# Attention and mixture of experts on one core: second batch's value chunks inside the steady attention run, another order of score products, router steps and dispatches

### Which function is being tuned?

```python
def attention(x, context):                        # 16 heads of 64
    xn = (x - mu) * rsqrt(var + EPS) * ln_gamma + ln_beta
    q = split_heads(xn @ W_q) * scale
    k, v = split_heads(split(context @ W_kv, 2))
    attn = softmax(einsum('bhid,bhjd->bhij', q, k))
    return join_heads(einsum('bhij,bhjd->bhid', attn, v)) @ W_out

def ffn(x):                                       # x is layer-normed
    probs = softmax(x @ Wg + bg)
    top_v, top_i = top_k(probs, 2)
    top_v = top_v / (top_v.sum(-1, keepdims=True) + 1e-06)
    for e in range(8):
        h = silu(x @ W1[e] + b1[e]) * (x @ W3[e] + b3[e])
        out = out + combine(top_v, top_i)[..., e:e + 1] * (h @ W2[e] + b2[e])

x = x + attention(layernorm(x), ctx)
x = x + ffn(layernorm(x))
```

### What was edited?

It changes the order of work, and moves some of it to other engines:

- The score products of the third and fourth tile are issued ahead of the last value outputs and of the transposes. The last two value outputs go through the rotating banks instead of banks 0 and 1.
- The second batch's three groups of value chunks are issued one each behind the first three attention tiles, not ahead of the first. The exponential of the second tile comes before the vo copies on ScalarE.
- The first router group's logits lie in the middle of the fifth tile's products with vo, its rank counts between the transposes of the seventh tile; the second group's follow.
- x + attention of the last two tiles is copied out by ScalarE and added by GpSimd, where VectorE added it.
- On VectorE own one-hots come ahead of the first row indices; in the second dispatch bases, ranks, tile hits and one-hots come ahead of the second gated product. The expert ids of the second dispatch are worked out on GpSimd in eight steps (VectorE had five). TensorE counts the last ranks inside the second up product and makes the row indices ahead of the second down product.
- At the end VectorE adds x2 to the second half of the output; before, TensorE added it by eight products with the identity and ScalarE copied the sum.

```diff
...
 out_row = sb("out_row", [P, NT], U32)
-ended = sb("ended", [1, NT - FULL, E])
+ended = sb("ended", [1, E, NT - FULL])
...
 EARLY_VO = 3
-stage += [("vo", i) for i in range(EARLY_VO)] + [("xnT", 2)] + [("vo", i) for i in range(EARLY_VO, len(vo_groups))]
+stage += [("xnT", 2)] + [("vo", i) for i in range(EARLY_VO)]
...
     stage += [("y", k) for k in pair if k not in Y_OWN]
+    if t + EARLY_VO < len(vo_groups):
+        stage += [("vo", t + EARLY_VO)]
...
-OWN = {("vT", 1): 3, ("vT", 2): 4, ("voT", 4): 0, ("voT", 5): 1}
+OWN = {("vT", 1): 3, ("vT", 2): 4}
...
-    sp.wait_ge(st_free, slot[("vo", len(vo_groups) - 1)] + 1)
+    sp.wait_ge(st_free, slot[("voT", len(h_groups) - 1)] + 1)
...
     for t in range(T):
-        if t >= LAG_T:
+        if LAG_T <= t < T - 1:
...
         elif t == 2:
-            pool.wait_ge(st_free, slot[("vo", len(vo_groups) - 1)] + 1)
+            pool.wait_ge(st_free, slot[("voT", len(h_groups) - 1)] + 1)
...
                       allow_small_or_imprecise_dtypes=True).then_inc(iota_n_ok, 1)
+    add_x(T - 1 - LAG_T)
...
+    def add_last(t):
+        pool.wait_ge(y_copied, t - FIRST + 1)
+        pool.wait_ge(x2_ok, t)
+        pool.tensor_tensor(x2[:, t, :], x_sb[:, t, :], y_out[:, t, :], ALU.add).then_inc(x2_ok, 1)
+    def other_experts():
+        pool.wait_ge(base_ok, 1)
+        pool.tensor_tensor(end_e[:, :], base[0:1, :], padded[0:1, :], ALU.add).then_inc(eid_p, 1)
+        pool.wait_ge(eid_p, 1)
+        pool.tensor_tensor(end_e[:, :], end_e[:, :], taken_e[0:1, :], ALU.add).then_inc(eid_p, 1)
+        pool.wait_ge(eid_p, 2)
+        pool.tensor_tensor(ended[:, :, :], iota_j[0:1, FULL:NT].rearrange("p (o j) -> p o j", o=1).broadcast_to([1, E, NT - FULL]),
+                           end_e[:, :].rearrange("p (e o) -> p e o", o=1).broadcast_to([1, E, NT - FULL]),
+                           ALU.subtract).then_inc(eid_p, 1)
+        pool.wait_ge(eid_p, 3)
+        pool.tensor_scalar(ended[:, :, :], ended[:, :, :], 0.0, None, ALU.is_ge).then_inc(eid_p, 1)
+        pool.wait_ge(eid_p, 4)
+        for k in range(3):
+            some = E >> (k + 1)
+            pool.tensor_tensor(ended[:, 0:some, :], ended[:, 0:some, :], ended[:, some:2 * some, :], ALU.add).then_inc(eid_p, 1)
+            pool.wait_ge(eid_p, 5 + k)
+        pool.tensor_scalar(eid[:, FULL:NT], ended[:, 0, :], float(E - 1), None, ALU.min).then_inc(eid_ok, 1)
     shift_logits(range(0, FIRST), G - 1, shift_ok)
+    for t in groups[2]:
+        add_last(t)
...
         if j == FULL:
-            last_powers()
+            other_experts()
         gather(j)
+    last_powers()
...
             exps(0)
+    exps(1)
...
-    for i, (b, g) in enumerate(vo_groups):
+    def empty_vo(i):
+        b, g = vo_groups[i]
...
         empty_chunks(("vo", i), g, vo[:, b])
-        if i == EARLY_VO - 1:
-            exps(1)
-            act.wait_ge(st_mm, slot[("xnT", 2)] + 1)
-            empty_xnT(2, stage_bank(("xnT", 2))).then_inc(st_free, 1)
-    def empty_pT(t):
+    act.wait_ge(st_mm, slot[("xnT", 2)] + 1)
+    empty_xnT(2, stage_bank(("xnT", 2))).then_inc(st_free, 1)
+    for i in range(EARLY_VO):
+        empty_vo(i)
+    def empty_pT(t, ahead_of=None, first=None):
         for i, g in enumerate(pt_groups):
+            if i == ahead_of:
+                first()
...
         empty_y(t)
+        if t + EARLY_VO < len(vo_groups):
+            empty_vo(t + EARLY_VO)
...
     exps(TB + LAG_T)
+    empty_x2T(0)
     empty_pT(TB + 1)
-    empty_x2T(0)
...
     normed(0)
-    empty_pT(TB + 2)
-    empty_x2T(1)
+    empty_pT(TB + 2, 1, lambda: empty_x2T(1))
...
     act.preload_act_table(ACT.Silu)
+    for t in groups[2]:
+        act.wait_ge(*((y_own, t - T + 4) if t in Y_OWN else (st_mm, slot[("y", t)] + 1)))
+        act.activation(y_out[:, t, :], y_bank(t), ACT.Copy).then_inc(y_copied, 1)
...
         act.activation(y_back[:, 0, t, :], y_back[:, 0, t, :], ACT.Copy, scale=gate_w[:, 0, t:t + 1]).then_inc(first_w, 1)
-    act.wait_ge(own_mm, 2)
-    act.activation(xn[:, TB:T, :], OWN_AT[1].rearrange("p (t d) -> p t d", d=P), ACT.Copy).then_inc(o_ok_2, 1)
...
                                ALU.is_equal))
-        dve.tensor_tensor(sel[:, g.start:g.stop, :], mask[:, g.start:g.stop, 0, :], mask[:, g.start:g.stop, 1, :],
-                          ALU.add).then_inc(sel_ok, 1)
+        with nc.allow_low_precision(reason="flags are zero or one"):
+            dve.tensor_reduce(sel[:, g.start:g.stop, :], mask[:, g.start:g.stop, :, :].rearrange("p t k e -> p t e k"),
+                              AX.X, ALU.add).then_inc(sel_ok, 1)
...
         link(dve.tensor_tensor(low_pad[:, :, 0:E], lower[:, :, :], over_pairs(padded[:, :], E), ALU.mult))
-        link(dve.tensor_reduce(base[:, :], low_pad[:, :, :], AX.X, ALU.add))
+        dve.tensor_reduce(base[:, :], low_pad[:, :, :], AX.X, ALU.add).then_inc(base_ok, 1)
+        dve.wait_ge(base_ok, 1)
...
                           ALU.mult).then_inc(hit_ok, 1)
-    def other_experts():
-        link(dve.tensor_tensor(end_e[:, :], base[0:1, :], padded[0:1, :], ALU.add))
-        link(dve.tensor_tensor(end_e[:, :], end_e[:, :], taken_e[0:1, :], ALU.add))
-        link(dve.tensor_tensor(ended[:, :, :], iota_j[0:1, FULL:NT].rearrange("p (j o) -> p j o", o=1).broadcast_to([1, NT - FULL, E]),
-                               end_e[:, :].rearrange("p (o e) -> p o e", o=1).broadcast_to([1, NT - FULL, E]), ALU.is_ge))
-        link(dve.tensor_reduce(eid_f[:, FULL:NT], ended[:, :, :], AX.X, ALU.add))
-        dve.tensor_scalar(eid[:, FULL:NT], eid_f[:, FULL:NT], float(E - 1), None, ALU.min).then_inc(eid_ok, 1)
...
     first_tiles()
+    first_one_hots()
+    load_expert(0)
...
     dve.tensor_scalar(idx[:, 0:FULL], FIRST_AT, row_base[:, 0:1], None, ALU.add).then_inc(idx_1_ok, 1)
-    first_one_hots()
-    add_direct(6)
-    add_direct(7)
+    late_stats(6)
+    late_stats(7)
     taken_blocks()
-    load_expert(0)
...
     gated(0)
-    other_bases()
-    other_experts()
...
     load_expert(2)
+    other_bases()
...
     blocks_of(2)
+    other_tiles()
+    one_hots(2)
+    gated(1)
...
     bias_down(0)
-    gated(1)
-    other_tiles()
-    one_hots(2)
...
     gated(2)
+    load_expert(3)
+    load_expert(4)
...
     dve.tensor_tensor(xn[:, 0:TB, :], xn[:, 0:TB, :], y_back[:, 1, 0:TB, :], ALU.add).then_inc(o_ok, 1)
+    dve.wait_ge(own_mm, 2)
+    dve.tensor_tensor(xn[:, TB:T, :], x2[:, TB:T, :], OWN_AT[1].rearrange("p (t d) -> p t d", d=P), ALU.add).then_inc(o_ok_2, 1)
...
             pe.wait_ge(s_sub, t - 1)
-        if t in (1, 2):
-            pe.wait_ge(st_free, slot[("vT", 2) if t == 1 else ("voT", 5)] + 1)
+        if t == 1:
+            pe.wait_ge(st_free, slot[("vT", 2)] + 1)
...
             pe.wait_ge(s_sub, T if bank_of[key] >= 3 else T - 1)
-        if key[0] == "vT" and key in OWN:
+        if key in OWN:
             emptied(OWN[key] + PB)
-        elif key in OWN:
-            pe.wait_ge(s_sub, 1)
...
     value_out(2)
+    score_mm(2)
     value_out(4)
-    score_mm(2)
+    score_mm(3)
...
         for t in range(T):
-            ins = pe.matmul(own_at(t), back_to[:, n, t * P:(t + 1) * P], y_sb[:, j % YR, :], start=(n == 0 and t == 0),
+            ins = pe.matmul(own_at(t), back_to[:, n, t * P:(t + 1) * P], y_sb[:, j % YR, :], start=(n == 0 and t % TB == 0),
...
-    for i in range(len(vo_groups)):
+    tokens_T(2, open_stage(("xnT", 2))).then_inc(st_mm, 1)
+    for i in range(EARLY_VO):
         value_chunks(i)
-        if i == EARLY_VO - 1:
-            for t in range(3, LEAD):
-                score_mm(t)
-            tokens_T(2, open_stage(("xnT", 2))).then_inc(st_mm, 1)
...
         bank = open_y(t)
-        if t == 0:
-            pe.wait_ge(st_free, slot[("vo", len(vo_groups) - 1)] + 1)
         attend(t, bank, range(CH))
+        if t + EARLY_VO < len(vo_groups):
+            value_chunks(t + EARLY_VO)
...
     tokens_x2T(0)
-    attend(TB, open_y(TB), range(CH))
+    bank = open_y(TB)
+    attend(TB, bank, range(CH // 2))
     logits(0)
+    attend(TB, bank, range(CH // 2, CH))
     attend(TB + 1, open_y(TB + 1), range(CH))
-    for i in range(len(pt_groups)):
-        prob_T(TB + 2, i)
+    prob_T(TB + 2, 0)
...
     tokens_x2T(1)
-    for i in range(len(pt_groups) - 1):
+    for i in range(1, len(pt_groups)):
+        prob_T(TB + 2, i)
+    logits(1)
+    for i in range(len(pt_groups)):
         prob_T(TB + 3, i)
-    logits(1)
-    prob_T(TB + 3, len(pt_groups) - 1)
...
     expert_xT(1)
-    count_ranks(2)
-    up(1)
+    up(1, lambda: count_ranks(2))
...
     expert_xT(4)
+    slot_rows(T * K, tile_hit, OTHER_AT, hit_ok, idx_mm)
...
     load_expert(4)
-    slot_rows(T * K, tile_hit, OTHER_AT, hit_ok, idx_mm)
...
     pe.wait_ge(xt_ok, NT)
-    for t in range(TB, T):
-        pe.matmul(own_at(t), ident[:, :], x2[:, t, :], start=(t == TB), stop=False, skip_group_check=True)
...
     pe.wait_ge(diag_ok, TB * K)
...
```

(3 more changed lines are left out.)

### Where does the old version spend its time?

How to read it: one execution, slowest core, us unless ns; L and a number is a source line. 1 busy time by engine, 2 the same in 40 slices (tenths; PEclk the granted TensorE clock), 3 DMA queues, 4 the chain that set the end, 5 groups by cost and what they waited for, 6 DMA issues and landing times.

```text
span 152.9 us, 4062 instructions
## 1 busy us (share of the span) xinstructions
PE 141.0 (92%) x1208; PEld 134.0 (88%) x1208; DVE 101.7 (66%) x313; ACT 77.3 (51%) x209; POOL 86.2 (56%) x106
## 2 busy tenths in 40 slices
PE   5998978889999999987988989999999999999991
PEld 5997857779998999986887889999999999999991
DVE  0529789969999996888686877347454364485441
ACT  3178483787464594940255223453675644634131
POOL 3542934395845787211785077777777777776000
PEclk9999999999999999999999999999999999999998
DMA  4999996140000002127967518987779776811343
GB/s 132 333 325 290 271 151 97 31 134 8 0 0 6 2 0 95 47 69 201 291 201 234 182 34 202 336 265 221 209 151 365 256 265 194 273 57 56 101 190 137
DMA packets 20013, 24.50 MB, mean 160 GB/s; under 512 B 3085, under 2 KB 11625, under 8 KB 19993
## 3 DMA queue, kind: packets, MB, share of 16 engines
q1 hardware_dynamic: 17952, 20.57, 47.3%
q0 software_dynamic: 1440, 2.82, 5.9%
q10 hardware_dynamic: 601, 0.87, 1.6%
HBM read 19.91 MB, written 4.33 MB: 159 GB/s over the span
## 4 chain that ended last, share of the span: by engine, by line
PE 76%; DVE 12%; ACT 5%; issue 2%; DMA 2%; DVEq 1%
PE psum L1407 23%; PE psum L1420 13%; PE psum L1469 9%; PE psum L1451 6%; PE psum L1176 3%; PE psum L1178 3%; PE psum L1177 3%; PE psum L1434 2%; DMA ctx_sb<-in_ctx_dram 2%; PE psum L1193 2%; ACT g_room L655 2%; PE psum L1210 1%; PE psum L1246 1%; DVE perm L935 1%; PE psum L1392 1%
## 5 line engine op out<-in xcount | busy, mean ns | idle before, releaser
L1407 PE MATMUL psum<-probT,w 128*128 128x128 f32 x368 | 45.2, 276 | 0.3 <-ACT probT L741 0.3
L1407 PEld LDWEIGHTS psum<-probT,w 128*128 128x128 f32 x368 | 43.0, 192 | 0.5 <-ACT probT L741 0.5
L752 ACT ACTIVATE prob<-psum,bias_col 128x128 f32<-128x128 f32 x92 | 26.3, 368 | 33.4 <-PE psum L1407 32.3
L1110 DVE SCALAR_TENSOR_TENSOR probT<-psum,bias_col,prob 128x128 f32<-128x128 f32 x92 | 26.1, 345 | 23.2 <-ACT prob L752 22.8
L585 POOL DMA_INDIRECT g_room<-xf_scratch,idx x22 | 22.1, 1003 | 17.6 <-DVE idx L1040 5.9
L1420 PE MATMUL psum<-w,probT 128*128 x184 | 24.6, 277 | 1.6 <-DVE probT L1110 1.6
L547 POOL TENSOR_TENSOR prob<-prob,rowsum 128x1232 f32<-128x1232 f32 x8 | 18.0, 2250 | 11.7 <-DVE rowsum L848 11.7
L1420 PEld LDWEIGHTS psum<-w,probT 128*128 128x128 f32 x184 | 22.4, 191 | 2.0 <-issue 2.0
L594 POOL DMA_INDIRECT y_scratch<-xnT,out_row x16 | 16.3, 1018 | 5.5 <-issue 4.0
L1469 PE MATMUL psum<-vo,probT 128*128 128x128 f32 (+1 forms) x160 | 19.3, 276 | 0.0
L1469 PEld LDWEIGHTS psum<-vo,probT 128*128 128x128 f32 (+1 forms) x160 | 18.5, 192 | 0.0
(11 more groups left out here) (181 smaller groups left out, 202.3 us busy)
## 6 DMA issues: line engine op xcount, KB each, us to landing
w<-in_L_ffn_W_dram SPq DMA_DIRECT2D x54, 256.0 KB, 5.4
early<-in_L_xattn_W_kv_dram SPq DMA_DIRECT2D x2, 512.0 KB, 5.9
y_scratch<-zero_rows SPq DMA_DIRECT2D x2, 512.0 KB, 8.7
x_sb<-in_x_dram SPq DMA_DIRECT2D x2, 256.0 KB, 4.8
early<-in_L_xattn_W_q_dram SPq DMA_DIRECT2D x1, 512.0 KB, 5.9
early<-in_L_xattn_W_out_dram SPq DMA_DIRECT2D x1, 512.0 KB, 8.3
early<-in_L_ffn_b_dram SPq DMA_DIRECT2D x1, 512.0 KB, 3.8
xf_scratch<-xf SPq DMA_DIRECT2D x2, 256.0 KB, 2.2
```

Of the source, the lines that this page charges most:

```text
L752: act.activation(silu[:, j % 2, c, :], psum[:, 2 * (j % 2), c * P:(c + 1) * P], ACT.Silu, bias=bias_col[:, 0, bass.ds(expert, 1), c]).then ...
L1110: dve.scalar_tensor_tensor(out=hT[:, j % 2, c, :], in0=psum[:, 2 * (j % 2) + 1, c * P:(c + 1) * P], scalar=bias_col[:, 1, bass.ds(expert[j ...
L1407: ins = pe.matmul(psum[:, 2 * (j % 2) + a, c * P:(c + 1) * P], w13[:, j % WR, a, c * P:(c + 1) * P], xt[:, j % XR, :], start=True, stop=True)
```

### How long did it take before?

| | us |
|---|---|
| median of three executions | 154.48 |
| lowest, highest | 154.41, 155.7 |
| the profiled execution | 154.62 |
| its span in the profile | 152.9 |
| TensorE matmuls busy | 141.0 (92%) |
| VectorE busy | 101.7 (66%) |
| ScalarE busy | 77.3 (51%) |
| GpSimd busy | 86.2 (56%) |

### What did the forecast say?

It took TensorE's bank hand-over stalls and the router's TensorE-to-VectorE chain of waits as bounds where the change acts; 1.8 + 0.6 + 1.1 + 0.8 = 4.3 us on one serial path gave 150.2 us, range 148.8 to 152.2.

### What happened to the run time?

The edit saved 1.3% of the run time.

The change makes the kernel 1.3% faster: ratio 0.987, 95% interval 0.984 to 0.990, median 153.13 us beside 155.01 us for the kernel before, timed with it. Timed again with the experiments it gave 0.9904 (0.987 to 0.994; 153.56 beside 155.08 us). The forecast was 150.2 us, range 148.8 to 152.2: the direction holds, but the gain is 1.5 to 1.9 us where 4.3 us were forecast.

What follows compares the result with a forecast made beforehand.

Steps and rivals of the forecast that it cites:

- attention 1.8: Start of attention: score products fill TensorE's first bank hand-over gap, value chunks move later; TensorE and VectorE gain 1.8 us.
- router 0.6: Router: counting ranks after the first of three transpose groups, not after all 1.09 us of transposes, saves about 0.6 us.
- second dispatch 1.1: Expert ids and additions off VectorE, tile hits before the second gated product: less TensorE starvation (0.75 and 0.88 us), 1.1 us.
- end 0.8: Final additions: TensorE's eight matmuls adding x2 (0.89 us) go, VectorE's addition replaces a 0.60 us copy; worth 0.8 us.
- The claim on the expert run: Expert tiles between second dispatch and end: the run is bound by TensorE and only shifts, so earlier gains carry through.
- the risk: GpSimd's eight expert-id steps behind its gathers delay weights 3 to 4 us: about 156.5 us; slower by over 1%: 0.04.
- The start: Start of attention: TensorE stalls 2.66 us before the first probability transposes at 31.33; about 1.1 us is moved, not saved.
- where TensorE runs without a gap: Attention tiles: the second batch's three value-chunk groups go behind value outputs; about 1.1 us of work moved, not saved.
- VectorE's addition takes the place of a copy: At the end, VectorE adding x2 replaces a copy of 0.60 us, while TensorE loses 0.89 us of matmuls.
- the condition that the reload land in time: At the end, the 0.8 us gain holds only if the reload of expert rows lands in time.

### Why the prediction came out too fast

The forecast was a sum of four gains, 4.3 us (attention 1.8, router 0.6, second dispatch 1.1, end 0.8), and the claim that the run of expert tiles between them is bound by TensorE and only shifts. The kernel gained 1.5 to 1.9 us. The largest cause is that GpSimd's queue, into whose way the change put 2.95 us of work, and not TensorE, set when that run ended.

**The claim on the expert run was the main failure.** GpSimd issues the gathers and scatters of that run in one serial queue, 38 of them at 1.29 us each. In the kernel before it needed 49.0 us from 91.95 and had about 0.6 us to spare. The change puts the powers of the last two token tiles (the exponentials of the router's logits, 2.95 us) in front of that run, where before they lay in a wait of 5.91 us. So the run began at 91.53, only 0.42 us earlier, though TensorE's second dispatch was over 2 us earlier, and the last scatter, the reload of the scattered rows and the final additions came as late as that queue let them: the last scatter started 1.47 us behind the eviction of its tile, where in the kernel before it was 0.56 us. Moving the powers alone in the kernel before made it 1.4% slower (157.08 beside 155.08 us). Taking them off GpSimd in the changed kernel, with a silu on ScalarE and three small steps on VectorE in their place, brought its ratio from 0.987 and 0.9904 (two timings) to 0.9792, a median of 151.57 us; the same edit in the kernel before did nothing (1.0003). So 1.2 to 1.7 us of the missing gain lie here. The forecast named GpSimd as the risk, but for the wrong steps: the expert ids, which it feared would hold back the weights, did not (TensorE's timeline shows no stall between 77 and 145 us); the move of the powers, in the same block of the diff, was overlooked.

**Attention, forecast 1.8 us, gave 0.55 us** (the attention part of the change alone on the kernel before: 0.9959, 0.993 to 0.998). The start was right: first transposes 2.6 us earlier, of which 1.1 us is work moved. What failed is the step that put the moved value chunks "where TensorE runs without a gap" and counted no wait for them there. From the first transposes to the router means (the router's first products) the stretch grew from 20.67 to 22.65 us, 1.98 us, of which chunks are 1.1 and waits, by difference, 0.9: in a tile the eight transposes behind the chunks took 1.33 us in place of 1.03, their second half held for 0.28 us by ScalarE's copy of the chunks. Each chunk group is one more hand-over through two banks that ScalarE empties. Two other places for the chunks gave no gain, as a wait for a ScalarE copy (0.19 to 0.34 us at a time) came up there.

**Router and second dispatch, forecast 0.6 and 1.1 us, came out near that,** by the traces; they were not run alone. From the means to the first rank counts the gain grows from 0.60 to 1.39 us, 0.8 us. To the third down product (started at 88.45 before; at 86.25 after, by the chain that ended last) it grows to (88.45 - 14.98) - (86.25 - 15.04) = 2.26 us, 0.9 us more. VectorE's own one-hots ahead of the first row indices are a part of it: with that order put back, on a kernel with the powers off GpSimd, 0.8 us were lost.

**The end, forecast 0.8 us, gave about 0.2 us alone** (the end part on the kernel before: 0.9987, 0.996 to 1.001, so none is possible too). The 0.89 us of products did come off TensorE, but the step "VectorE's addition takes the place of a copy" failed: the copy had run on ScalarE, and the new addition waits in VectorE's queue behind steps that themselves waited 0.49 us for the reload. In the whole change the condition that the reload land in time failed for TensorE as well, which waited 0.61 us for it.

With the powers off GpSimd the changed kernel is 3.2 us faster than before (154.79 to 151.57 us). Its trace, counted from the first score product, splits a gain of 3.12 us: 0.56 us up to the router means, 0.78 from there to the first rank counts, 1.14 to the third down product (at 86.81 there, counted from 15.82), 0.26 to the eviction of tile 20 at the end of the expert run, and 0.38 behind it. So what is then short of 4.3 us is attention, by 1.2 us, and the end, by 0.4 us, less what the other parts gave over their forecast.

### What carries over to other kernels?

Before a run is called bound by its busiest engine, count the serial instructions of every queue that feeds it: 38 of 1.29 us were 49.0 us, 0.6 us short of the limit, while the profile's page called that engine 56% busy over the span (the 0.30 us between two instructions does not count as busy). A move into another engine's queue is priced by what stands behind it there, so look for what the moved work pushes out of a wait (here 5.91 us). Work put into a full pipeline costs its duration and the waits of one more hand-over through the banks (here 1.98 us for 1.1 us of chunks).

### What did the runs show of the hardware?

- A gather's span on GpSimd is not its latency: in the kernel after the first took 1.25 us on GpSimd and its rows landed 4.76 us after its start, which held TensorE until 76.23. From the timeline:

```profile
71.42 1.25 POOL L618 DMA_INDIRECT g_room<-xf_scratch,idx  x1 [2.52 <-DVE idx L1129]
...
76.23 0.33 PE L1429 MATMUL psum<-ident,g_room 128*128 128x128 f32 x1 [0.29 <-DMA g_room<-xf_scratch,idx]
```

  The Trainium skill, Perfetto Trace Analysis, section "DMA Instruction — SWDGE (GPSIMD)", says that the span ends when descriptors are written, not when data has moved; the trace agrees.
- Powers on GpSimd cost more the more columns they have: 2.95 us for 16, 1.68 and 1.65 us for 8. Three small steps on VectorE and one silu replaced them at no cost that showed (1.0003 in the kernel before).
- A small VectorE operation took twice its time while GpSimd added tensors. From the timeline of the kernel after:

```profile
68.44 0.46 POOL L583 TENSOR_TENSOR x<-x_sb,xf 128x128 f32<-128x128 f32 x1 [1.14 <-ACT xf L778]
68.55 0.38 DVE L1007 TENSOR_TENSOR start<-pair_bound,floor_i 128x12 f32<-128x12 f32 x1
```

  The same operation in the kernel before, where VectorE makes that addition and GpSimd has nothing to do at that time:

```profile
69.69 0.17 DVE L964 TENSOR_TENSOR start<-pair_bound,floor_i 128x12 f32<-128x12 f32 x1
```

  It took 0.17 us in each of the five kernels without GpSimd's addition there, and 0.36 to 0.38 us in each of the nine with it. The Trainium skill, GPSIMD Engine Reference, section "8. Key points", says that the two share their SBUF interfaces and that VectorE instructions with two SBUF inputs contend; 0.38 beside 0.17 us fits that.
